# VectorE and ScalarE without a loop, and the first tile's layer 1 in plain fp32

## The chip, the cores and the metric

The kernel runs on one core of one Trainium2 chip. The metric is device time in microseconds (us) of one execution, as the median of several. TensorE does the matrix products into PSUM, VectorE and ScalarE read PSUM and SBUF, GpSimd adds and gathers rows, and SyncE issues the other DMAs.

## The reference

A tower of a recommender model for 512 samples. Each sample has 32 ids; each picks a row of 32 numbers from a table of its own, which gives e[b, f, d]. Two layers of a compressed interaction network follow, then a small perceptron:

```python
x0 = prev = e                                   # (512, 32, 32)
for W in (filter_0, filter_1):                  # (32*32, 128), (32*128, 128)
    z = einsum('bhd,bmd->bhmd', x0, prev).reshape(b, h * m, d)
    prev = relu(einsum('bpd,pn->bnd', z, W)); outs.append(prev)
z = sum(concatenate(outs, axis=1), axis=-1)     # (512, 256)
h = concatenate([z, dense_ctx], axis=1)         # (512, 272)
h = relu(h @ W_top1 + b_top1); h = relu(h @ W_top2 + b_top2)
y = h @ W_top3                                  # (512, 1)
```

## The kernel before

**Tiles.** A tile is 128 samples (a block) by four of the 32 values of d: 512 columns. There are 32 tiles (`NT`), taken in pairs -1 to 15 by a function `pair_of_tiles(pair)` that each engine has; a tile goes through 16 steps s. Work of layer 2 of tile t stands beside work of layer 1 of tile t + 1 and staging of tile t + 2. Constants such as `PRODUCT = [20, 23, 19, 24, 16]` say at which place a piece stands: place 16 to 31 is step 0 to 15 of the tile before its own, a place under 16 lies one tile earlier still.

**Layer 1** of a tile multiplies x by five shifts of itself over the fields (j = 0 to 4). ScalarE stages the tile (L483), TensorE transposes it (L862), ScalarE copies the result (L501), and SyncE makes the shifted copies by DMA. VectorE multiplies (`product1`, L683). Shifts 0 and 1 go into a plain fp32 matmul (L917). Shifts 2, 3 and the short shift 4 are split: ScalarE rounds the product to fp32r (`round_z1`, `few_hi`), VectorE takes the remainder (`take_rest1` L691, `few_lo` L699), and TensorE adds hi x hi, hi x lo and lo x hi (L908 to L911, L902). The sums lie in the PSUM bank acc1. ScalarE's relu rounds them (L522), VectorE takes the remainder of that (L715) and a sum (L312).

**Layer 2** (`mix`, L920) is 32 PSUM uses a tile, two a step, three fp32r matmuls each (L932 to L934), in six banks used in turn. Of a step's two uses VectorE multiplies one by x and adds it up in four instructions (`add_step`, L741 and L747), and ScalarE multiplies the other (`make_terms`, L541), whose terms GpSimd adds (L404). A bank is free when its reader has signalled.

**The first tile.** No DMA shifts it: VectorE copies it four times, shifted (`move_first`, L709), and TensorE transposes those copies into banks (L877). Ahead of that TensorE runs `WARM` warming matmuls (L886), whose result nobody reads, after the lookups in the small tables (L833). Weights are rounded before the first tile: ScalarE rounds w2 (L466), the parts of w1 (L469, L470), dense and w_dense (L472, L473); VectorE takes the remainders (L637 in four pieces, L652, L656), and those of dense in tile 1, step 1 (L644, L647).

**Loops.** On VectorE and ScalarE `over_pairs` writes out pairs -1, 0 and 15, and a hardware loop (`Fori`) runs pairs 1 to 14. TensorE has a loop of its own over pairs 1 to 14, GpSimd and SyncE have theirs.

Of the kernel before, what the change touches and what calls it, by code (L numbers as in the profile page):

```python
# [37 lines left out]
P = 128  # L38
# [17 lines left out]
J = 5  # L56
# [4 lines left out]
WARM = 6  # L61
# [53 lines left out]
def tower(nc, a, tables, out):  # L115
    small = [k_tiles(table) for table in tables if table.shape[0] <= SMALL_ROWS]
    most = max(small)
    with ExitStack() as ctx:
# [53 lines left out]
        terms = sb("terms", [P, TERMS, ED, HG, N2])  # L172
        acc4_p = sb("acc4_p", [P, 2, ED, HG, N2])
# [25 lines left out]
        def whole_z1(tile, j):  # L199

            if j == 2:
                return acc1[:]
            return (x_bank if due(tile) else first_x_bank)[:]
# [21 lines left out]
        s_moved = sem("s_moved")  # L225
# [236 lines left out]
        def _(act):  # L462
# [5 lines left out]
            act.wait_ge(s_w1, 1)  # L468
            nc.scalar.activation(w_few[:], w1[0:FEW, J - 1], ACT.Copy).then_inc(s_w_few_hi, 1)  # L469
            nc.scalar.activation(w1_hi[:], w1[:, WHOLE:J - 1], ACT.Copy).then_inc(s_w1_hi, 1)  # L470
            act.wait_ge(s_dense_in, DENSE_IN)
            nc.scalar.activation(dense_f[:], dense[:], ACT.Copy).then_inc(s_dense_hi, 1)  # L472
            nc.scalar.activation(w_dense_f[:], w_dense[:], ACT.Copy).then_inc(s_dense_hi, 1)  # L473
# [29 lines left out]
            def few_hi(tile):  # L503

                act.wait_ge(s_z_few, tile + 1)
                if due(tile):
                    act.wait_ge(s_l1, J * tile)
                nc.scalar.activation(few[:], acc1[0:FEW], ACT.Copy).then_inc(s_few_hi, 1)  # L508

            def round_z1(tile, j):  # L510

                act.wait_ge(s_z1[j], tile + 1)
                if due(tile):
                    act.wait_ge(s_l1, J * (tile - 1) + j + 1)
                nc.scalar.activation(z1_hi[:, j - WHOLE], whole_z1(tile, j), ACT.Copy).then_inc(
                    s_z1_hi[j], 1)
# [28 lines left out]
            def pair_of_tiles(pair):  # L545
                for p in range(2):
                    for s in range(STEPS):
                        for tile, its_pair, par in layer1_work(pair, p, s, STAGE):
                            stage(tile, its_pair, par)
                        for tile, its_pair, par in layer1_work(pair, p, s, SCALE):  # L550
                            copy_scale(tile, its_pair, par)
                        for tile, _, par in layer1_work(pair, p, s, X_REP):
                            copy_x(tile, par)
                        for tile, _, _ in layer1_work(pair, p, s, FEW_HI):
                            few_hi(tile)
                        for j in Z1_HI:
                            for tile, _, _ in layer1_work(pair, p, s, Z1_HI[j]):
                                round_z1(tile, j)
# [5 lines left out]
            over_pairs(act, pair_of_tiles)  # L564
# [19 lines left out]
        def _(dve):  # L584
# [56 lines left out]
            def rests_of_dense():  # L641
# [9 lines left out]
            dve.wait_ge(s_w_few_hi, 1)  # L651
            nc.vector.tensor_tensor(w_few[2 * F:], w1[2 * F:FEW, J - 1],  # L652
                                    w_few[2 * F:].bitcast(F32), ALU.subtract).then_inc(
                                        s_w_few, 1)
            dve.wait_ge(s_w1_hi, 1)
            nc.vector.tensor_tensor(w1_lo[:], w1[:, WHOLE:J - 1], w1_hi[:].bitcast(F32),  # L656
                                    ALU.subtract).then_inc(s_w1_lo, 1)
            for n in range(G // 2 - 1):
                rest_of_w2(n)
            dve.wait_ge(s_zeroed, 2)  # L660

            def product1(tile, j):

                few_rows = j == J - 1
                rows = slice(0, FEW if few_rows else P)
                if due(tile):
                    shifted, x = rolled[rows, j], x_bank[rows]
                    dve.wait_ge(s_rolled[j], 16 * (1 if few_rows else Q) * tile)
                    if few_rows:
                        dve.wait_ge(s_few, tile)  # L670
                        dve.wait_ge(s_sum1, tile)
                    elif j < WHOLE:
                        dve.wait_ge(s_l1, J * (tile - 1) + j + 1)
                else:
                    shifted, x = banks_rolled[j][rows], x_first[rows]
                    dve.wait_ge(s_x_rep, 1)
                    dve.wait_ge(s_first[j], 1)
                if j == 2:
                    dve.wait_ge(s_few, tile + 1)
                if j == 3:  # L680
                    dve.wait_ge(s_z1[1], tile + 1)
                dest = acc1[rows] if few_rows else z1[:, j] if j < WHOLE else whole_z1(tile, j)
                nc.vector.tensor_tensor(dest, shifted, x, ALU.mult).then_inc(  # L683
                    s_z_few if few_rows else s_z1[j], 1)

            def take_rest1(tile, j):

                dve.wait_ge(s_z1_hi[j], tile + 1)
                if due(tile):
                    dve.wait_ge(s_l1, J * (tile - 1) + j + 1)  # L690
                nc.vector.tensor_tensor(z1_lo[:, j - WHOLE], whole_z1(tile, j),  # L691
                                        z1_hi[:, j - WHOLE].bitcast(F32),
                                        ALU.subtract).then_inc(s_z1_lo[j], 1)

            def few_lo(tile):

                dve.wait_ge(s_few_hi, tile + 1)
                part = few[F:2 * F]
                nc.vector.tensor_tensor(part, acc1[F:2 * F], part.bitcast(F32),  # L699
                                        ALU.subtract).then_inc(s_few, 1)  # L700

            def move_first():

                dve.wait_ge(s_staged, 1)
                for j in range(J - 1):
                    of_d = staged[:, 0].rearrange("p d q f -> p d (q f)")
                    moved = bass.AP(tensor=of_d.tensor, offset=of_d.offset + Q * j,
                                    ap=[list(step) for step in of_d.ap[:2]] + [[1, Q], [1, F]])
                    nc.vector.tensor_copy(rolled[:, j].rearrange("p (d q f) -> p d q f", d=TD, q=Q),  # L709
                                          moved).then_inc(s_moved, 1)  # L710
# [56 lines left out]
            def sum_relu2(tile, pair, par):  # L767
                if not isinstance(tile, int) or tile < NT - 1:
# [15 lines left out]
            def pair_of_tiles(pair):  # L784
                for p in range(2):
                    tile = 2 * pair + p
                    for s in range(STEPS):
# [5 lines left out]
                        for u, _, _ in layer1_work(pair, p, s, FEW_LO):  # L793
                            few_lo(u)
                        for j in Z1_LO:
                            for u, _, _ in layer1_work(pair, p, s, Z1_LO[j]):
                                take_rest1(u, j)
# [6 lines left out]
                        if isinstance(tile, int) and tile == 1 and s == 1:  # L804
                            rests_of_dense()
                        if isinstance(tile, int) and tile == NT - 2 and s == 1:
                            add_blocks_done()
                        if isinstance(tile, int) and tile == NT - 1 and s == 1:
# [8 lines left out]
            rest_of_w2(G // 2 - 1)  # L817
            over_pairs(dve, pair_of_tiles)
# [6 lines left out]
        def _(pe):  # L825
# [28 lines left out]
            def transposes(tile, p):  # L854
# [3 lines left out]
                if live(tile):  # L858
                    pe.wait_ge(s_x_rep, tile + 2)
                    pe.wait_ge(s_z1_lo[3], tile + 2)  # L860
# [6 lines left out]
            def first_rolled(j):  # L867

                for d in range(TD):
                    if j < J - 1:  # L870
                        rows, of_d = P, rolled[:, j, P * d:P * (d + 1)]
                        pe.wait_ge(s_moved, j + 1)
# [8 lines left out]
            def first_layer1():  # L881
# [6 lines left out]
                first_rolled(J - 1)  # L888
                for j in range(J - 1):
                    first_rolled(j)  # L890
                pe.wait_ge(s_w1, 1)
                layer1(0, 0)
                transposes(-1, 1)
                pe.wait_ge(s_w1_lo, 1)
                pe.wait_ge(s_w_few, 1)
                for j in range(1, J):
                    layer1(0, j)

            def layer1(tile, j):
# [5 lines left out]
                if j >= WHOLE:  # L905
                    i = j - WHOLE
                    pe.wait_ge(s_z1_hi[j], tile + 1)
                    nc.tensor.matmul(acc1[:], w1_hi[:, i], z1_hi[:, i], start=False, stop=False)  # L908
                    nc.tensor.matmul(acc1[:], w1_lo[:, i], z1_hi[:, i], start=False, stop=False)  # L909
                    pe.wait_ge(s_z1_lo[j], tile + 1)  # L910
# [4 lines left out]
                if j == 0:  # L915
                    pe.wait_ge(s_z1_lo[2], tile + 1)
# [162 lines left out]
```

## Time and profile before

| | us |
|---|---|
| median of 3 runs | 940.49 (939.66 to 941.11) |
| the profiled execution | 940.06 |
| its span, from the first to the last instruction | 938.2 |

The profile is of one execution. Engines are PE (TensorE), PEld (its weight loads), DVE (VectorE), ACT (ScalarE), POOL (GpSimd) and SP (SyncE); L683 is line 683. A row in order of time gives the start, the duration, the engine and line, what is written from what, and in brackets how long the engine stood idle before and what ended that. "issue" means that nothing which the profile shows ended it. Rows with x4 are four instructions merged. TensorE's clock is given as a share of the full one.

### The profile page before, as it was taken

To read this page: it belongs to the slowest core of one execution; us is meant where nothing else is said; L and a number is where in the kernel's file an instruction comes from. 1 tells how busy PE (TensorE), PEld (TensorE's weight loads), DVE (VectorE), ACT (ScalarE), POOL (GpSimd) and SP (SyncE) were. 2 spreads that over 40 slices of the span, in tenths; PEclk is the share of its full clock that TensorE was granted. 3 is DMA by queue.
4 is the path that set the end of the run, shared out by engine and by line. 5 is a ranking of instruction groups with operands and counts; after the bars stand their busy time and mean duration, and the time that the engine had idled before them with its cause. 6 is when DMAs were issued, how large, how long until landed. Compare 5 with 4: busy or idle time off the path is not lost.

```text
span 938.2 us, 18854 instructions
## 1 busy us (share of the span) xinstructions
PE 893.8 (95%) x3664; PEld 669.4 (71%) x3664; DVE 801.4 (85%) x2452; ACT 700.6 (75%) x2289; POOL 733.2 (78%) x408
## 2 busy tenths in 40 slices
PE   4699999999999999999999999999999999999998
PEld 2376777776768777676877767677776767777674
DVE  6689987988989798898979889897988989798992
ACT  2377887787878778787878878787887878788773
POOL 6758888877988888897988889888777777767771
PEclk9899999999999999999999999999999999999999
DMA  8022221111222211122221112222111121211100
GB/s 312 13 57 57 57 57 51 34 43 42 57 57 56 54 34 45 40 56 57 56 56 34 44 39 56 57 56 56 32 42 34 53 55 53 54 34 42 32 1 0
DMA packets 34088, 48.40 MB, mean 52 GB/s; under 512 B 11201, under 2 KB 13809, under 8 KB 33874
## 3 DMA queue, kind: packets, MB, share of 16 engines
q1 hardware_dynamic: 30322, 45.76, 17.2%
q0 software_dynamic: 3680, 1.89, 1.2%
q14 instruction: 80, 0.66, 0.2%
q8 instruction: 6, 0.10, 0.0%
HBM read 9.00 MB, written 0.00 MB: 10 GB/s over the span
## 4 chain that ended last, share of the span: by engine, by line
PE 85%; DVE 9%; issue 5%; DMA 1%; DVEq 1%; ACT 0%; SPq 0%
PE bank L932 24%; PE bank L934 22%; PE bank L933 22%; PE acc L917 6%; DVE small_rows L747 4%; PE acc L908 2%; PE acc L909 2%; PE acc L911 2%; PE x_bank L862 1%; DVE small_rows L741 1%; PE acc L902 1%; PE bank L995 1%; DMA k_of_sb<-in_k_of 1%; PE bank L833 1%; DVE rolled L612 1%
## 5 line engine op out<-in xcount | busy, mean ns | idle before, releaser
L404 POOL TENSOR_TENSOR acc_p<-acc_p,terms 128x1024 f32<-128x1024 f32 x223 | 535.9, 2403 | 146.5 <-ACT terms L541 143.0
L541 ACT ACTIVATE terms<-bank,scale 128x128 f32<-128x128 f32 x1792 | 508.6, 390 | 131.4 <-PE bank L934 124.7
L747 DVE SCALAR_TENSOR_TENSOR small_rows<-bank,scale,small_rows 128x128 f32<-128x128 f32 x1920 | 535.8, 343 | 65.1 <-PE bank L934 63.8
L932 PE MATMUL bank<-w_hi,cur_hi 128*128 128x512 f32 x1024 | 436.3, 426 | 20.7 <-DVE small_rows L747 19.3
L934 PE MATMUL bank<-w_hi,cur_lo 128*128 128x512 f32 x1024 | 404.9, 395 | 0.0
L933 PE MATMUL bank<-w_lo,cur_hi 128*128 128x512 f32 x1024 | 404.8, 395 | 0.0
L932 PEld LDWEIGHTS bank<-w_hi,cur_hi 128*128 128x128 f32 x1024 | 192.4, 188 | 100.7 <-DVE small_rows L747 49.0
L933 PEld LDWEIGHTS bank<-w_lo,cur_hi 128*128 128x128 f32 x1024 | 192.7, 188 | 55.3 <-issue 14.8
L934 PEld LDWEIGHTS bank<-w_hi,cur_lo 128*128 128x128 f32 x1024 | 192.4, 188 | 46.2
L541 ACT ACTIVATE acc_p<-bank,scale 128x128 f32<-128x128 f32 x256 | 72.8, 371 | 10.1 <-PE bank L934 10.1
L683 DVE TENSOR_TENSOR acc<-rolled,x_bank 96x512 f32<-96x512 f32 (+1 forms) x62 | 42.5, 686 | 39.1 <-issue 37.2
L917 PE MATMUL acc<-z,w 128*128 128x512 f32 x128 | 68.3, 616 | 5.7 <-DVE z_lo L691 4.9
L376 POOL DMA_INDIRECT next_rows<-in_tbl,next_ids x64 | 61.4, 959 | 10.3 <-issue 3.0
L376 POOL DMA_INDIRECT rows<-in_tbl,ids_sb x51 | 52.3, 1026 | 16.5 <-issue 9.4
L416 POOL TENSOR_TENSOR acc<-small_rows 128x512 f32<-128x512 f32 x31 | 40.7, 1312 | 6.1 <-DVE small_rows L747 5.6
L312 DVE SCALAR_TENSOR_TENSOR sum<-acc,sum 128x512 f32 (+1 forms) x64 | 44.8, 699 | 0.0
L410 POOL TENSOR_TENSOR small_rows<-acc_p 128x512 f32<-128x512 f32 x31 | 41.0, 1323 | 1.5 <-POOL next_ids L386 0.4
L683 DVE TENSOR_TENSOR z<-rolled,x_bank 128x512 f32<-128x512 f32 x62 | 42.0, 678 | 0.0
L483 ACT ACTIVATE staged<-rows 128x512 f32 (+1 forms) x32 | 38.5, 1203 | 0.7 <-POOLq L437 0.7
L508 ACT ACTIVATE few<-acc 96x512 fp32r<-96x512 f32 x32 | 19.1, 598 | 26.5 <-DVE acc L683 26.5
L741 DVE TENSOR_SCALAR small_rows<-bank,scale 128x128 f32<-128x128 f32 x128 | 38.3, 339 | 0.5 <-PE bank L934 0.5
L917 PEld LDWEIGHTS acc<-z,w 128*128 128x128 f32 x128 | 23.1, 192 | 16.2 <-issue 12.0
(94 smaller groups left out, 486.5 us busy)
## 6 DMA issues: line engine op xcount, KB each, us to landing
rolled<-x_rep SPq DMA_DIRECT2D x496, 64.0 KB, 2.1
rolled<-x_rep SPq DMA_DIRECT2D x31, 192.0 KB, 2.6
w<-in_w SPq DMA_DIRECT2D x1, 2048.0 KB, 12.8
w_top_sb<-in_w_top SPq DMA_DIRECT2D x2, 512.0 KB
next_rows<-in_tbl,next_ids POOLq DMA_INDIRECT x64, 2.4
small_ids<-in_small_ids SPq DMA_DIRECT2D x1, 832.0 KB, 4.9
rows<-in_tbl,ids_sb POOLq DMA_INDIRECT x51, 2.7
small_rows<-in_small_rows SPq DMA_DIRECT2D x1, 704.0 KB, 9.2
```

What stands on the lines that cost most here:

```text
L312: return eng.scalar_tensor_tensor(out=part, in0=src, scalar=0.0, in1=part, op0=ALU.max, op1=ALU.add)
L376: nc.gpsimd.indirect_dma_start(out=dest[:, f, :], out_offset=None, in_=tables[f], in_offset=bass.IndirectOffsetOnAxis(ap=of_ids[:, f:f + 1 ...
L404: nc.gpsimd.tensor_tensor(acc4_p[:, par], acc4_p[:, par], terms[:, place], ALU.add).then_inc(s_added_p, 1)
L410: nc.gpsimd.tensor_tensor(halves[:, par, ED:], acc4_p[:, par, :, 0:2], acc4_p[:, par, :, 2:4], ALU.add).then_inc(s_folded, 1)
L541: last = nc.scalar.activation(dest[:, c, hh], bank[:, N2 * hh:N2 * (hh + 1)], ACT.Copy, scale=scale[:, par, h, d:d + 1])
L683: nc.vector.tensor_tensor(dest, shifted, x, ALU.mult).then_inc(s_z_few if few_rows else s_z1[j], 1)
L741: nc.vector.tensor_scalar(total, src, x_h, None, ALU.mult).then_inc(s_added_v, 1)
L747: nc.vector.scalar_tensor_tensor(out=total, in0=src, scalar=x_h, in1=total, op0=ALU.mult, op1=ALU.add).then_inc(s_added_v, 1)
L917: nc.tensor.matmul(acc1[:], w1[:, j], z1[:, j], start=j == 0, stop=False).then_inc(s_l1, 1)
L932: nc.tensor.matmul(bank[:], hi, w2_hi[:, g], start=True, stop=False)
L933: nc.tensor.matmul(bank[:], hi, w2_lo[:, g], start=False, stop=False)
L934: nc.tensor.matmul(bank[:], lo, w2_hi[:, g], start=False, stop=True).then_inc(s_mixed, 1)
```

## The change

VectorE's and ScalarE's `over_pairs` now calls `pair_of_tiles` for each pair from -1 to 15 in Python, so that their programs are written out with constants in the waits; the loops of TensorE, GpSimd and SyncE stay. Tile 0's layer 1 takes five plain fp32 matmuls: its products go into `z1_first`, a part of the buffer of terms that is not yet in use, in the order 4, 2, 0, 1, 3, and its roundings and remainders go away. The roundings of w1, dense and w_dense move into tile 0 on ScalarE (steps 1, 5 and 7). VectorE takes one remainder of w2 in front of the first tile, two behind its products, the last in tile 0, step 5; the remainders of w1 in tile 0, step 3; those of dense in tile 1, step 5. Each shifted copy has a semaphore of its own, and there are four warming matmuls in place of six.

```diff
-WARM = 6
+WARM = 4
+FIRST_ORDER = [4, 2, 0, 1, 3]
...
+        z1_first = terms[:, 0:J * COLS // (ED * HG * N2) + 1].rearrange(
+            "p t c k n -> p (t c k n)")[:, 0:J * COLS].rearrange("p (j c) -> p j c", j=J)
...
-        def over_pairs(eng, pair_of_tiles):
-
-            pair_of_tiles(-1)
-            pair_of_tiles(0)
-            with eng.Fori(1, LAST) as pair:
+        def over_pairs(pair_of_tiles):
+
+            for pair in range(-1, LAST + 1):
                 pair_of_tiles(pair)
-            pair_of_tiles(LAST)
...
+                        if (pair, p, s) == (0, 0, 1):
+                            round_w1()
+                        if (pair, p, s) == (0, 0, 5):
+                            round_dense()
+                        if (pair, p, s) == (0, 0, 7):
+                            round_w_dense()
                         if live(2 * pair + p):
                             make_terms(2 * pair + p, p, s)
...
-            for n in range(G // 2 - 1):
-                rest_of_w2(n)
+            rest_of_w2(0)
...
+                done = s_z_few if few_rows else s_z1[j]
+                if not due(tile):
                     dve.wait_ge(s_x_rep, 1)
                     dve.wait_ge(s_first[j], 1)
+                    nc.vector.tensor_tensor(z1_first[rows, j], banks_rolled[j][rows],
+                                            x_first[rows], ALU.mult).then_inc(done, 1)
+                    return
...
                         if live(tile):
                             add_step(tile, p, s)
-                        if isinstance(tile, int) and tile == 1 and s == 1:
+                        if tile == -1 and s == 11:
+                            rest_of_w2(1)
+                            rest_of_w2(2)
+                        if tile == 0 and s == 3:
+                            rests_of_w1()
+                        if tile == 0 and s == 5:
+                            rest_of_w2(3)
+                        if tile == 1 and s == 5:
                             rests_of_dense()
...
             move_first()
-            rest_of_w2(G // 2 - 1)
-            over_pairs(dve, pair_of_tiles)
+            over_pairs(pair_of_tiles)
...
                 transposes(-2, 0)
-                first_rolled(J - 1)
-                for j in range(J - 1):
+                for j in FIRST_ORDER:
                     first_rolled(j)
                 pe.wait_ge(s_w1, 1)
-                layer1(0, 0)
-                transposes(-1, 1)
-                pe.wait_ge(s_w1_lo, 1)
-                pe.wait_ge(s_w_few, 1)
-                for j in range(1, J):
-                    layer1(0, j)
+                for n, j in enumerate(FIRST_ORDER):
+                    few_rows = j == J - 1
+                    rows = slice(0, F if few_rows else P)
+                    pe.wait_ge(s_z_few if few_rows else s_z1[j], 1)
+                    nc.tensor.matmul(acc1[:], w1[rows, j], z1_first[rows, j], start=n == 0,
+                                     stop=n == J - 1).then_inc(s_l1, 1)
+                    if n == 1:
+                        transposes(-1, 1)
...
                 if j >= WHOLE:
                     i = j - WHOLE
-                    pe.wait_ge(s_z1_hi[j], tile + 1)
+                    if not due(tile - 1):
+                        pe.wait_ge(s_w_few, 1)
+                        pe.wait_ge(s_w1_lo, 1)
+                    pe.wait_ge(s_z1_hi[j], tile)
```

## Rows read from the trace of the kernel before

**Rows 1.** The page, part 1 (busy us) and part 4 (chain by engine).

```profile
PE 893.8 (95%) x3664; PEld 669.4 (71%) x3664; DVE 801.4 (85%) x2452; ACT 700.6 (75%) x2289; POOL 733.2 (78%) x408
...
PE 85%; DVE 9%; issue 5%; DMA 1%; DVEq 1%; ACT 0%; SPq 0%
```

**Rows 2.** Table of waits, VectorE: us in total, times, longest.

```profile
DVE acc L683 <- issue: 37.2, 13, 2.9
```

**Rows 3.** VectorE in order of time, tiles 0 to 4, step 10.

```profile
65.64 1.13 DVE L747 SCALAR_TENSOR_TENSOR small_rows<-bank,scale,small_rows 128x128 f32<-128x128 f32 x4 [0.38 <-PE bank L934]
...
94.68 1.13 DVE L747 SCALAR_TENSOR_TENSOR small_rows<-bank,scale,small_rows 128x128 f32<-128x128 f32 x4 [0.38 <-PE bank L934]
...
120.92 1.13 DVE L747 SCALAR_TENSOR_TENSOR small_rows<-bank,scale,small_rows 128x128 f32<-128x128 f32 x4 [0.36 <-PE bank L934]
...
147.07 1.13 DVE L747 SCALAR_TENSOR_TENSOR small_rows<-bank,scale,small_rows 128x128 f32<-128x128 f32 x4 [0.36 <-PE bank L934]
...
159.60 0.69 DVE L683 TENSOR_TENSOR acc<-rolled,x_bank 96x512 f32<-96x512 f32 x1 [2.89 <-issue]
...
175.54 1.13 DVE L747 SCALAR_TENSOR_TENSOR small_rows<-bank,scale,small_rows 128x128 f32<-128x128 f32 x4 [0.38 <-PE bank L934]
```

**Rows 4.** VectorE in order of time, in tiles 0 and 1.

```profile
58.63 0.68 DVE L691 TENSOR_TENSOR z_lo<-acc,z_hi 128x512 fp32r<-128x512 f32 x1
...
77.95 1.87 DVE L644 TENSOR_TENSOR dense_f<-dense_sb,dense_f 32x512 fp32r<-32x512 f32 x1
79.85 1.67 DVE L647 TENSOR_TENSOR w_dense_f<-w_dense,w_dense_f 32x512 fp32r<-32x512 f32 x1
```

**Rows 5.** TensorE in order of time, behind a jump of VectorE's loop.

```profile
161.38 0.50 PE L932 MATMUL bank<-w_hi,cur_hi 128*128 128x512 f32 x1 [1.17 <-DVE small_rows L747]
```

**Rows 6.** One stretch: its us, engines' busy us, TensorE's clock, DMA.

```profile
155.00:160.00 5.00, 5.00 (x23) 3.86 (x21) 2.11 (x8) 3.27 (x13) 4.58 (x3) 1.00 0.46 127
```

**Rows 7.** ScalarE in order of time, at the start.

```profile
29.87 1.10 ACT L483 ACTIVATE staged<-rows 128x512 f32<-128x512 f32 x1 [0.73 <-POOLq L437]
31.72 0.60 ACT L501 ACTIVATE x_first<-bank 128x512 f32<-128x512 f32 x1 [0.74 <-PE bank L862]
```

**Rows 8.** TensorE in order of time, at the start.

```profile
24.10 5.31 PE L886 MATMUL acc<-w,ident_sb 128*128 128x512 f32 x12
31.02 0.66 PE L862 MATMUL bank<-ident_sb,staged 128*128 128x128 f32 x4 [1.61 <-ACT staged L483]
...
32.37 1.97 PE L877 MATMUL bank<-ident_sb,rolled 128*128 128x128 f32 x16 [0.25 <-DVE rolled L709]
39.21 2.04 PE L917 MATMUL acc<-z,w 128*128 128x512 f32 x2 [4.88 <-DVE z_lo L691]
...
45.57 0.40 PE L902 MATMUL acc<-few,w_few 96*128 96x512 f32 x1
47.39 0.50 PE L932 MATMUL bank<-w_hi,cur_hi 128*128 128x512 f32 x1 [1.41 <-DVE cur_lo L715]
```

**Rows 9.** VectorE in order of time, at the start.

```profile
27.83 0.28 DVE L652 TENSOR_TENSOR w_few<-w,w_few 32x128 fp32r<-32x128 f32 x1 [0.37 <-ACT w_few L469]
...
28.48 3.49 DVE L637 TENSOR_TENSOR w_lo<-w,w_hi 128x1024 fp32r<-128x1024 f32 x3
31.89 1.48 DVE L709 COPY rolled<-staged 128x512 f32<-128x512 f32 x4
...
34.42 0.68 DVE L683 TENSOR_TENSOR acc<-bank,x_first 96x512 f32<-96x512 f32 x1
```

**Rows 10.** The chain in order of time, in tile 3.

```profile
141.06 0.86 PE acc L917 x2
```

**Rows 11.** TensorE in order of time, in tile 0.

```profile
59.46 1.10 PE L917 MATMUL acc<-z,w 128*128 128x512 f32 x2
```

**Rows 12.** One stretch of the start, columns as in rows 6.

```profile
38.00:39.00 1.00, 0.00 (x0) 0.00 (x0) 1.00 (x3) 1.00 (x2) 0.88 (x1) 0.51 0.12 16
```

More of the change, by code:

```diff
@@ L197, in tower, with whole_z1 @@
         banks_rolled, first_x_bank = banks[0:J], banks[J]
[L199 to L203, printed above, removed]
+        def whole_z1(j):
+            return acc1[:] if j == 2 else x_bank[:]
         s_ids = sem("s_ids")
@@ L224, in tower @@
         s_x_rep = sem("s_x_rep")
-        s_moved = sem("s_moved")
+        s_moved = [sem(f"s_moved{j}") for j in range(J - 1)]
         s_small_ids = sem("s_small_ids")
@@ L467, in _, with round_w1, round_dense, round_w_dense @@
                     s_w2_hi, 1)
[L468 to L473, printed above, removed]
+            def round_w1():
+                act.wait_ge(s_w1, 1)
+                nc.scalar.activation(w_few[:], w1[0:FEW, J - 1], ACT.Copy).then_inc(s_w_few_hi, 1)
+                nc.scalar.activation(w1_hi[:], w1[:, WHOLE:J - 1], ACT.Copy).then_inc(s_w1_hi, 1)
+            def round_dense():
+                act.wait_ge(s_dense_in, DENSE_IN)
+                nc.scalar.activation(dense_f[:], dense[:], ACT.Copy).then_inc(s_dense_hi, 1)
+            def round_w_dense():
+                act.wait_ge(s_dense_in, DENSE_IN)
+                nc.scalar.activation(w_dense_f[:], w_dense[:], ACT.Copy).then_inc(s_dense_hi, 1)
             def stage(tile, pair, p):
@@ L505, in few_hi @@
                 act.wait_ge(s_z_few, tile + 1)
[L506 to L507 removed]
+                act.wait_ge(s_l1, J * tile)
                 nc.scalar.activation(few[:], acc1[0:FEW], ACT.Copy).then_inc(s_few_hi, 1)
@@ L681, in product1 @@
+                if few_rows:
+                    dve.wait_ge(s_sum1, tile)
+                    dest = acc1[rows]
+                elif j < WHOLE:
+                    dve.wait_ge(s_l1, J * (tile - 1) + j + 1)
+                    dest = z1[:, j]
+                elif j == 2:
+                    dve.wait_ge(s_few, tile)
+                    dest = whole_z1(j)
+                else:
                     dve.wait_ge(s_z1[1], tile + 1)
-                dest = acc1[rows] if few_rows else z1[:, j] if j < WHOLE else whole_z1(tile, j)
@@ L683, in product1 @@
-                nc.vector.tensor_tensor(dest, shifted, x, ALU.mult).then_inc(
-                    s_z_few if few_rows else s_z1[j], 1)
+                    dest = whole_z1(j)
+                nc.vector.tensor_tensor(dest, rolled[rows, j], x_bank[rows], ALU.mult).then_inc(
+                    done, 1)
             def take_rest1(tile, j):
[L688 to L691, printed above, removed]
+                dve.wait_ge(s_z1_hi[j], tile)
@@ L692, in take_rest1 @@
+                dve.wait_ge(s_l1, J * tile)
+                nc.vector.tensor_tensor(z1_lo[:, j - WHOLE], whole_z1(j),
                                         z1_hi[:, j - WHOLE].bitcast(F32),
@@ L695, in few_lo @@
             def few_lo(tile):
-                dve.wait_ge(s_few_hi, tile + 1)
+                dve.wait_ge(s_few_hi, tile)
                 part = few[F:2 * F]
@@ L704, in move_first @@
                 dve.wait_ge(s_staged, 1)
-                for j in range(J - 1):
+                for j in FIRST_ORDER[1:]:
                     of_d = staged[:, 0].rearrange("p d q f -> p d (q f)")
@@ L767, in sum_relu2 @@
             def sum_relu2(tile, pair, par):
-                if not isinstance(tile, int) or tile < NT - 1:
+                if tile < NT - 1:
                     dve.wait_ge(s_folded, 2 * (tile + 1))
@@ L859, in transposes @@
                     pe.wait_ge(s_x_rep, tile + 2)
-                    pe.wait_ge(s_z1_lo[3], tile + 2)
+                    pe.wait_ge(s_z1_lo[3], tile + 1)
                 for d in range(TD):
@@ L915, in layer1 @@
                 if j == 0:
-                    pe.wait_ge(s_z1_lo[2], tile + 1)
+                    pe.wait_ge(s_z1_lo[2], tile)
                 nc.tensor.matmul(acc1[:], w1[:, j], z1[:, j], start=j == 0,
```

59 lines of the change are left out of this document (25 added, 34 removed).

## The prediction

> **What bounds the kernel now.** The page comes first: its chain of work that ended last lies on TensorE for 85% of the span, with VectorE at 9% and "issue" at 5% [rows 1]. "Issue" is time in which an engine waited for nothing that the profile shows, so I look for it in the table of waits. One row holds nearly all of it outside TensorE: VectorE, at the product that opens a tile (L683), waits 37.2 us in 13 pieces [rows 2]. VectorE's loop over pairs 1 to 14 jumps back 13 times, and 13 of the first products carry the wait, so each jump costs VectorE some 2.9 us.
>
> What that does to TensorE is read from VectorE's order of time, at one and the same place of six successive tiles (the group of four in step 10 at which VectorE has caught up and waits for TensorE) [rows 3]. From tile 2 to tile 3 the place comes 147.07 - 120.92 = 26.15 us later: no jump, and TensorE sets the pace. From tile 1 to 2 it is 26.24 us; this stretch crosses the border of a pair into the loop by falling into it, without a jump. From tile 3 to 4 it is 175.54 - 147.07 = 28.47 us, with the jump in front of the product at 159.60. So a jump is worth 28.47 - 26.15 = 2.32 us to the kernel, and VectorE absorbs the rest of its 2.9 us. From tile 0 to tile 1 it is 94.68 - 65.64 = 29.04 us, which is 2.9 us too much for another reason: the two dense remainders (1.87 and 1.67 us) in tile 1 [rows 4].
>
> TensorE's row tells the same. Some 1.1 us after VectorE's product started it begins a matmul at 161.38 after 1.17 us of idleness that VectorE's adding ended [rows 5]. TensorE's own loop stays in the change, so its jump must be priced: that jump lies near 156 us, and in the stretch from 155 to 160 us TensorE is busy for 5.00 of 5.00 us [rows 6]. It shows no stall there, and nothing new can come to light when VectorE's goes.
>
> Ahead of the first mix (47.39 us) a chain runs through all engines; it is costed below [rows 7 to 9].
>
> **VectorE's loop written out.** 13 jumps x 2.32 us = 30.2 us. The bounds: 0, if straight code stalls as often, and 13 x 2.9 = 37.7 us, VectorE's whole wait; I take the measured step of the pace, because TensorE runs both neighbouring tiles at 26.15 us without a gap. The two tiles also say that the other engines can hold that pace. ScalarE's jump I cost at nothing: the order of time has no such wait on it, and what ScalarE loses there is covered by waits for TensorE. If that cover were short, it would show at the same border and at most at VectorE's price, 2.32 us for each of 13.
>
> The Trainium skill ("Runtime: NRT & Kernel Launch", section "Instruction fetch mechanics") says that code is prefetched in sequence and that a taken branch to a target outside the window waits for a fetch. By that rule VectorE's 13 waits go, but each jump of TensorE's loop could owe one as well; the trace agrees on VectorE and shows none on TensorE (5.00 of 5.00 us busy), so the sum goes by the trace.
>
> **The start.** ScalarE stages tile 0 at 29.87, when GpSimd's signal (L437) comes, and not because its roundings held it [rows 7]; taking them away in front moves nothing. TensorE's first transposes start at 31.02 as before [rows 8]. They run at 1.97 / 16 = 0.123 us each, so 24 of them (4 for x, 20 for the five shifts) end at 31.02 + 2.95 = 33.97, if none waits. Their inputs: VectorE's copies began at 31.89, held by three remainders of w2 [rows 9]; now only one of these stands in front, so they start at staging's end, 30.97, at 1.48 / 4 = 0.37 us each. The first is done at 31.4 where TensorE wants it at 32.0, the last at 32.5. The x copy ends at 31.72 + 0.60 = 32.32 [rows 7]. VectorE's five products then run from 32.55 at about 0.62 us each and end near 35.7. Before, the first product began only at 34.42 [rows 9], and the waits for rounding and remainder pushed TensorE's first matmul of layer 1 to 39.21 [rows 8].
>
> TensorE's layer 1 is now five plain matmuls. At the higher clock one takes 0.86 us [rows 10]; five and the four transposes of tile 1 make 4.3 + 0.49 = 4.8 us, from 33.97 to 38.8, and the products stay ahead of it (the last is wanted at 37.9). About 0.17 us more pass until the last result is out (0.40 us recorded against a pitch of 0.23). From the last matmul's end to the first mix it is 47.39 - 45.97 = 1.42 us [rows 8], which is unchanged: the remainder of the relu waits behind two remainders of w2 that end near 38.0, in time. So the first mix starts near 40.35 instead of 47.39: 7.0 us. Bounds: nothing, if TensorE runs all of it at half clock (below), and 9.2 us, if layer 1 were limited only by the products' end at 35.7 plus one matmul with its 0.17 us and the same 1.42 us.
>
> **Tile 0 takes what was moved.** VectorE gets the remainders of w1 after step 3 (28.48 - 27.83 = 0.65 us) and one remainder of w2 after step 5 (3.49 / 3 = 1.16 us) [rows 9]. Behind them in VectorE's order stands the remainder z_lo of step 6, for which TensorE's layer 1 waits. In the trace it ends at 58.63 + 0.68 = 59.31, and TensorE takes it at 59.46 [rows 4, 11]: no slack. So all 1.8 us are on the path. Bounds: 0 and 1.8. ScalarE's three roundings there (some 1.6 us) I cost at nothing: ScalarE waits for TensorE or VectorE in every tile; uncovered they would add 1.6.
>
> **Tile 1.** The dense remainders move from step 1 to step 5. They cost 2.9 us now. I leave this as it is; between -2.9 us, if the later place has slack for all of it, and +0.7 (their whole 3.6 us). Two fewer warming matmuls save nothing, since TensorE waits for staging behind them either way. The end of the kernel is untouched.
>
> **Sum.** 938.2 - 30.2 - 7.0 + 1.8 = 902.8 us of span. The profiled execution took 940.06, 1.86 us more than its span, so 904.7; the median of the runs is 0.43 us above that execution, and by that it becomes 905.1 us, which is the forecast.
>
> **Rivals.**
> 1. The clock falls in the longer gap. TensorE's granted clock went to half near 38.0 [rows 12], in a stretch in which it had stood still since the last transpose (34.34) [rows 8]. With four warming matmuls in place of six (5.31 / 6 = 0.89 us each) the gap in front of the transposes grows from 1.6 us, behind which the clock was still whole, to 3.4 us. If it falls there, 24 transposes take about 0.21 us each (+2.2) and perhaps one matmul at half rate (+0.9): 907.3 to 908.2; all five at half, as 2.04 us for the pair of records at 39.21 shows [rows 8], would be +6.5, 911.6. The Trainium skill ("TensorE: Matmul & The Clock Gate", section "HAM oscillation — how this bites in real kernels") warns of gaps of this kind and speaks against the shorter warm-up; no row here has a gap of just this length. 14%.
> 2. GpSimd or ScalarE becomes the bound at the faster pace. GpSimd is busy for 78% of the span [rows 1], and each tile becomes 1.15 us shorter on average. Against it: tiles 2 and 3 ran at 26.15 with gathers in them. Where a block of rows is moved, a microsecond or two could be lost, twice: 907 to 909. 7%.
> 3. A jump's stall stays in every pair: TensorE's own loop owes one that VectorE's wait hides today, or straight code stalls once for each pair. The loop then gains nothing: 905.1 + 30.2 = 935.3. For it: the two loops jump within a few microseconds of each other. Against it: the full stretch from 155 to 160 us [rows 6], in which TensorE's jump lies ahead of VectorE's wait. 4%.
> 4. Slower: straight code of VectorE is fetched so late that a stall of 2.32 us falls into every tile, 31 of them: 905.1 + 71.9 = 977. It decides from (30.2 + 5.2) / 2.32 = 15.3, so from 16 stalls on. For it: VectorE's code becomes many times as long. Against it: no such wait in any straight stretch. 3%.
> 5. The moved remainders are hidden, or the dense ones cost less in step 5: 902 to 903.3. 12%.
>
> **How the numbers follow.** My forecast has 60%, by itself 903.5 to 906.5. Rivals 1, 2 and 5 lie at 902 to 909 but for the far end of 1, so 901.5 to 909.5 leaves out the two stalls and some tails, under 2 in 10. About 0.2%, 1.9 us, is what can be told from no change. Only rival 4 is slower: 3%. Same: 1%. Faster: 96%.
>
> **What would show it.** The wait of L683 for "issue" gone from the table; the step-10 places 26.15 us apart from tile 2 to tile 29; the first mix at 40 to 41 us; TensorE's clock at 1.00 from the transposes on; VectorE's remainders in tile 0 and a place of tile 1 some 29 us behind tile 0's. A wait for "issue" spread over many lines of VectorE, TensorE's loop showing a gap of its own, or transposes at 0.21 us would prove me wrong.

## The result and the profile after

The changed kernel takes 909.77 us (median; 908.92 to 910.99) against 940.36 for the kernel before on the same chip, a ratio of 0.9676 with an interval of 0.9659 to 0.9692. It is faster, by 30.6 us; forecast were 35.4 us, and 909.77 lies just above the range's upper end, 909.5. The profiled execution took 909.40 us with a span of 907.6, against the 902.8 that the sum gave: 4.8 us are missing.

The page of the changed kernel: busy time and instructions by engine, then the chain that ended last.

```profile
PE 878.3 (97%) x3659; PEld 673.7 (74%) x3659; DVE 805.2 (89%) x2449; ACT 697.2 (77%) x2286; POOL 736.5 (81%) x408
...
PE 90%; DVE 5%; POOL 2%; issue 1%; DMA 0%; ACT 0%; DVEq 0%; POOLq 0%; ACTq 0%
```

"Issue" has fallen from 5% to 1% [rows 1]. The table of VectorE's waits (us in total, times, longest) says the same: the row of the first product (now L702) for "issue", 37.2 us before [rows 2], is gone. The wait for TensorE leads, and the first product waits 2.2 us in all, for a transfer.

```profile
DVE small_rows L765 <- PE bank L964: 69.5, 124, 1.6
...
DVE acc L702 <- DMA rolled<-x_rep: 2.2, 2, 1.9
```

VectorE in order of time: the remainders in tiles 0 and 1, and the place in step 10 that [rows 3] followed, for tiles 0 to 4 and 30.

```profile
48.71 2.10 DVE L668 TENSOR_TENSOR w_few<-w,w_few 32x128 fp32r<-32x128 f32 x1
50.84 0.42 DVE L672 TENSOR_TENSOR w_lo<-w,w_hi 128x256 fp32r<-128x256 f32 x1
...
53.85 1.57 DVE L651 TENSOR_TENSOR w_lo<-w,w_hi 128x1024 fp32r<-128x1024 f32 x1
55.35 0.68 DVE L709 TENSOR_TENSOR z_lo<-acc,z_hi 128x512 fp32r<-128x512 f32 x1
...
62.35 1.13 DVE L765 SCALAR_TENSOR_TENSOR small_rows<-bank,scale,small_rows 128x128 f32<-128x128 f32 x4 [0.38 <-PE bank L964]
...
80.83 2.02 DVE L658 TENSOR_TENSOR dense_f<-dense_sb,dense_f 32x512 fp32r<-32x512 f32 x1
82.87 2.72 DVE L661 TENSOR_TENSOR w_dense_f<-w_dense,w_dense_f 32x512 fp32r<-32x512 f32 x1
...
93.98 1.13 DVE L765 SCALAR_TENSOR_TENSOR small_rows<-bank,scale,small_rows 128x128 f32<-128x128 f32 x4 [0.36 <-PE bank L964]
...
120.12 1.13 DVE L765 SCALAR_TENSOR_TENSOR small_rows<-bank,scale,small_rows 128x128 f32<-128x128 f32 x4 [0.36 <-PE bank L964]
...
146.25 1.13 DVE L765 SCALAR_TENSOR_TENSOR small_rows<-bank,scale,small_rows 128x128 f32<-128x128 f32 x4 [0.36 <-PE bank L964]
...
172.38 1.13 DVE L765 SCALAR_TENSOR_TENSOR small_rows<-bank,scale,small_rows 128x128 f32<-128x128 f32 x4 [0.36 <-PE bank L964]
...
854.21 1.13 DVE L765 SCALAR_TENSOR_TENSOR small_rows<-bank,scale,small_rows 128x128 f32<-128x128 f32 x4 [0.38 <-PE bank L964]
```

From tile 1 on the places stand 26.14, 26.13 and 26.13 us apart, also across the border from tile 3 to 4, where the jump was. From tile 0 to 1 it is 31.63 us.

TensorE in order of time: the start, tile 0, and tile 1.

```profile
25.03 5.00 PE L912 MATMUL acc<-w,ident_sb 128*128 128x512 f32 x8
30.57 0.66 PE L888 MATMUL bank<-ident_sb,staged 128*128 128x128 f32 x4 [0.54 <-ACT staged L491]
...
31.50 1.91 PE L903 MATMUL bank<-ident_sb,rolled 128*128 128x128 f32 x16
...
35.79 2.74 PE L921 MATMUL acc<-terms,w 128*128 128x512 f32 x6
39.94 0.50 PE L962 MATMUL bank<-w_hi,cur_hi 128*128 128x512 f32 x1 [1.41 <-DVE cur_lo L733]
...
53.05 0.47 PE L962 MATMUL bank<-w_hi,cur_hi 128*128 128x512 f32 x1 [2.60 <-DVE small_rows L765]
...
56.17 1.10 PE L947 MATMUL acc<-z,w 128*128 128x512 f32 x2 [1.50 <-DVE z_lo L709]
...
86.46 2.04 PE L947 MATMUL acc<-z,w 128*128 128x512 f32 x2 [3.90 <-DVE z_lo L709]
```

GpSimd in order of time beside those remainders; the row at 82.43 is the second of the two adds that run on from 79.87.

```profile
48.24 2.41 POOL L402 TENSOR_TENSOR acc_p<-acc_p,terms 128x1024 f32<-128x1024 f32 x1
51.97 2.38 POOL L402 TENSOR_TENSOR acc_p<-acc_p,terms 128x1024 f32<-128x1024 f32 x1 [1.31 <-ACT terms L547]
...
79.87 2.42 POOL L402 TENSOR_TENSOR acc_p<-acc_p,terms 128x1024 f32<-128x1024 f32 x1
82.43 2.62 POOL L402 TENSOR_TENSOR acc_p<-acc_p,terms 128x1024 f32<-128x1024 f32 x1
```

And stretches of tile 1 (us; busy us of PE, PEld, DVE, ACT, POOL; TensorE's granted clock; DMA's busy share and GB/s).

```profile
84.00:85.00 1.00, 0.00 (x0) 0.00 (x0) 1.00 (x1) 0.00 (x0) 1.00 (x1) 1.00 0.00 0
...
86.00:87.00 1.00, 0.54 (x1) 0.50 (x2) 1.00 (x4) 0.00 (x0) 0.98 (x2) 0.50 0.02 8
...
89.00:90.00 1.00, 1.00 (x5) 0.77 (x5) 0.93 (x3) 0.00 (x0) 0.00 (x0) 0.86 0.00 0
```

The difference of the two spans, piece by piece (the places of before from [rows 3] and [rows 8]; tile 30's place lay at 884.91 there):

| piece | before | after | change | forecast |
|---|---|---|---|---|
| to the first mix | 47.39 | 39.94 | -7.45 | -7.0 |
| first mix to tile 0's place | 18.25 | 22.41 | +4.16 | +1.8 |
| tile 0's to tile 1's place | 29.04 | 31.63 | +2.59 | 0 |
| tile 1's to tile 30's place | 790.23 | 760.23 | -30.00 | -30.2 |
| from there to the end | 53.29 | 53.39 | +0.1 | 0 |

So the loop and the start came as forecast, and the 4.8 us are lost in tiles 0 and 1. The lost time lies at the moved remainders. w_few took 0.28 us at the start of the kernel before [rows 9] and takes 2.10 in tile 0; the dense remainders took 1.87 and 1.67 us in step 1 [rows 4] and take 2.02 and 2.72 in step 5. Set against GpSimd's rows, each slow one ends a fixed time behind an add: w_few at 50.81, 0.16 us after the add that ended at 48.24 + 2.41 = 50.65; w2's at 55.42, 1.07 after 54.35; dense_f at 82.85, 0.56 after 82.29; w_dense_f at 85.59, 0.54 after 85.05. These are the remainders' own lengths (0.28, 1.21, 0.68, 0.68 where nothing disturbs them) less 0.12 to 0.14 us each. They look as if they only began when the add ended.

**Theory A.** A VectorE instruction that reads both of its inputs from SBUF stands until GpSimd's running add is done; in tile 1 TensorE's clock also falls behind the longer stand. **Rival B:** these shapes are slow at these places, whatever GpSimd does. **Rival C:** transfers slow them; against it, the DMA share is 0.00 in the stretches from 53 to 55 and from 82 to 86 us, in which w2's remainder and w_dense_f stand. **Rival D:** the straight code or the plain first tile costs tiles 0 and 1 something of its own.

### The profile page after: what moved, and what is told of

It reads as the page before. It is cut to its first block, busy times and chain, and to the rows that moved or that the text cites. A ratio compares the mean times of both kernels' runs of the same rounds, so it can differ in the third digit from the quotient of the medians.

```text
span 907.6 us, 16247 instructions
## 1 busy us (share of the span) xinstructions
PE 878.3 (97%) x3659; PEld 673.7 (74%) x3659; DVE 805.2 (89%) x2449; ACT 697.2 (77%) x2286; POOL 736.5 (81%) x408
## 4 chain that ended last, share of the span: by engine, by line
PE 90%; DVE 5%; POOL 2%; issue 1%; DMA 0%; ACT 0%; DVEq 0%; POOLq 0%; ACTq 0%
PE bank L962 25%; PE bank L963 25%; PE bank L964 25%; PE acc L947 6%; DVE small_rows L765 2%; POOL rows L374 2%; PE acc L941 2%; PE acc L938 2%; PE acc L939 2%; PE x_bank L888 1%; PE acc L929 1%; PE bank L1025 1%; PE acc L921 1%; DVE small_rows L759 0%; DVE w L838 0%
## 5 line engine op out<-in xcount | busy, mean ns | idle before, releaser
L962 PE MATMUL bank<-w_hi,cur_hi 128*128 128x512 f32 x1024 | 431.0, 421 | 6.3 <-DVE small_rows L765 4.9
L947 PE MATMUL acc<-z,w 128*128 128x512 f32 x124 | 64.5, 602 | 5.5 <-DVE z_lo L709 5.4
L310 DVE SCALAR_TENSOR_TENSOR sum<-acc,sum 128x512 f32<-128x512 f32 x64 | 48.0, 750 | 0.0
L702 DVE TENSOR_TENSOR acc<-rolled,x_bank 96x512 f32<-96x512 f32 (+1 forms) x62 | 42.4, 683 | 2.2 <-DMA rolled<-x_rep 2.2
L491 ACT ACTIVATE staged<-rows 128x512 f32<-128x512 f32 x32 | 39.2, 1224 | 4.9 <-POOLq L435 4.9
L408 POOL TENSOR_TENSOR small_rows<-acc_p 128x512 f32<-128x512 f32 x31 | 41.1, 1326 | 1.6 <-POOL next_ids L384 0.4
L702 DVE TENSOR_TENSOR z<-rolled,x_bank 128x512 f32<-128x512 f32 x62 | 41.9, 676 | 0.0
L938 PE MATMUL acc<-z_hi,w_hi 128*128 128x512 f32 x62 | 26.8, 433 | 0.0
```

The source lines that it names most:

```text
L310: return eng.scalar_tensor_tensor(out=part, in0=src, scalar=0.0, in1=part, op0=ALU.max, op1=ALU.add)
L408: nc.gpsimd.tensor_tensor(halves[:, par, ED:], acc4_p[:, par, :, 0:2], acc4_p[:, par, :, 2:4], ALU.add).then_inc(s_folded, 1)
L702: nc.vector.tensor_tensor(dest, rolled[rows, j], x_bank[rows], ALU.mult).then_inc(done, 1)
L947: nc.tensor.matmul(acc1[:], w1[:, j], z1[:, j], start=j == 0, stop=False).then_inc(s_l1, 1)
L962: nc.tensor.matmul(bank[:], hi, w2_hi[:, g], start=True, stop=False)
```

## The experiments

**The loop alone.** The kernel before, with the pairs of VectorE and ScalarE written out.

```diff
-            pair_of_tiles(-1)
-            pair_of_tiles(0)
-            with eng.Fori(1, LAST) as pair:
+            for pair in range(-1, LAST + 1):
                 pair_of_tiles(pair)
-            pair_of_tiles(LAST)
```

> The kernel before with VectorE's and ScalarE's programs written out, and nothing else. By the step that I measured, 13 jumps x 2.32 us, it takes 940.4 - 30.2 = 910 us, VectorE's wait for "issue" at the first product is gone, and the first mix still starts near 47.4 us. If straight code stalls as well, or the loop of TensorE comes to light, it is 920 us or more. If the misses of the forecast (4.8 us too little gained) come from the loop and not from tiles 0 and 1, it is about 915 us.

910.39 us (ratio 0.9674, 0.9656 to 0.9692). That is 13 jumps at their forecast price, and almost the whole gain of the change. The loops of both engines were written out together; before, only VectorE's table of waits had a row for "issue" [rows 2], and ScalarE's had none.

**The first tile alone.** The changed kernel with the hardware loops back.

```diff
...
-            for pair in range(-1, LAST + 1):
-                pair_of_tiles(pair)
+            pair_of_tiles(-1)
+            pair_of_tiles(0)
+            with eng.Fori(1, LAST) as pair:
+                pair_of_tiles(pair)
+            pair_of_tiles(LAST)
...
```

> The changed kernel with both loops back over pairs 1 to 14. Theory A (VectorE's remainders with two SBUF inputs wait for GpSimd's add; the start gains 7.4 us, tile 0 loses 4.2 and the stretch from tile 0 to 1 another 2.6 against before): 940.4 - 7.4 + 4.2 + 2.6 = 940 us, nearly no gain. Rival (the moved remainders cost what they cost before, 1.8 us, and the rest was lost in the straight code): 940.4 - 7.4 + 1.8 = 935 us.

939.71 us (ratio 0.9983, 0.9971 to 0.9995): about 1 us instead of the 5.2 that the terms for the start and tile 0 promised. VectorE's table of waits has its "issue" row again:

```profile
DVE acc L705 <- issue: 38.4, 13, 3.0
```

The dense remainders take 2.02 and 2.72 us here too, with the loops in place: they are not the straight code's doing. In this profile w_few and w2's remainder meet GpSimd's adds at other moments, and take 1.22 us (from 50.86) and 2.48 us (from 55.12) instead of 2.10 and 1.57. They still end 0.14 us after the add that ends at 51.94 and 1.08 us after the one that ends at 56.52. So the lengths change, and the distance from the add's end stays.

**The dense remainders back in step 1 of tile 1.**

```diff
-                        if tile == 1 and s == 5:
+                        if tile == 1 and s == 1:
                             rests_of_dense()
```

> The changed kernel with the remainders of dense back in tile 1, step 1. Theory A: at step 1 they meet the end of one add of GpSimd and its two shorter folds, cost about 3.6 us as before instead of 4.8, TensorE stands still for less than 2 us at a time and its clock stays whole: step 10 of tile 1 lies 29 us behind that of tile 0 instead of 31.6, and the kernel takes 907 us. Rival B (they cost the same anywhere, being slow by their shape): no change, 909 to 910 us.

907.54 us (ratio 0.9642, 0.9625 to 0.9659). VectorE in order of time, the remainders and the places of tiles 0 and 1:

```profile
61.85 1.13 DVE L765 SCALAR_TENSOR_TENSOR small_rows<-bank,scale,small_rows 128x128 f32<-128x128 f32 x4 [0.38 <-PE bank L964]
...
74.17 1.88 DVE L658 TENSOR_TENSOR dense_f<-dense_sb,dense_f 32x512 fp32r<-32x512 f32 x1
76.08 1.68 DVE L661 TENSOR_TENSOR w_dense_f<-w_dense,w_dense_f 32x512 fp32r<-32x512 f32 x1
...
90.88 1.13 DVE L765 SCALAR_TENSOR_TENSOR small_rows<-bank,scale,small_rows 128x128 f32<-128x128 f32 x4 [0.36 <-PE bank L964]
```

29.03 us from place to place, the 29.04 of before. So in the profiled executions the move from step 1 to step 5 makes up the 2.59 us of the table; the medians are 2.2 us apart, and the intervals of the two ratios touch. Both durations are still more than twice 0.68. GpSimd in order of time says why:

```profile
73.07 2.42 POOL L402 TENSOR_TENSOR acc_p<-acc_p,terms 128x1024 f32<-128x1024 f32 x1
75.57 1.64 POOL L408 TENSOR_TENSOR small_rows<-acc_p 128x512 f32<-128x512 f32 x1
```

dense_f ends at 76.05, 0.56 us after the add, and w_dense_f at 77.76, 0.55 us after the fold behind it (L408, GpSimd's smaller add of one half of a finished sum to the other).

**The dense remainders with one input in PSUM**, at step 5 as in the change. They read a full bank in place of dense and w_dense, so the dense part of the result is another one.

```diff
+                dve.wait_ge(s_z1[2], 2)
+                dve.wait_ge(s_z1_hi[2], 2)
-                nc.vector.tensor_tensor(dense_f[F:2 * F], dense[F:2 * F],
+                nc.vector.tensor_tensor(dense_f[F:2 * F], acc1[F:2 * F],
...
-                nc.vector.tensor_tensor(w_dense_f[2 * F:], w_dense[2 * F:],
+                nc.vector.tensor_tensor(w_dense_f[2 * F:], acc1[2 * F:3 * F],
```

> The changed kernel, where the two remainders of dense subtract from a part of the PSUM bank acc1 instead of from dense and w_dense in SBUF: same place, same shape, same output, one SBUF input instead of two, and the dense part of the result is another. Theory A: each takes 0.7 us instead of 2.0 and 2.7, TensorE stands still for well under 1 us, its clock stays whole, the stretch from tile 0 to tile 1 is 26.5 us instead of 31.6, and the kernel takes 904.5 us. Rival B (slow by shape) or C (held up by DMA traffic at this place): durations of 2 us or more stay, 909 to 910 us.

905.45 us (ratio 0.9619, 0.9601 to 0.9638). VectorE's two remainders with tile 1's place behind them, and then GpSimd, both in order of time:

```profile
83.26 0.68 DVE L660 TENSOR_TENSOR dense_f<-acc,dense_f 32x512 fp32r<-32x512 f32 x1
83.98 0.69 DVE L663 TENSOR_TENSOR w_dense_f<-acc,w_dense_f 32x512 fp32r<-32x512 f32 x1
...
91.70 1.13 DVE L767 SCALAR_TENSOR_TENSOR small_rows<-bank,scale,small_rows 128x128 f32<-128x128 f32 x4 [0.36 <-PE bank L966]
```

```profile
82.30 4.93 POOL L402 TENSOR_TENSOR acc_p<-acc_p,terms 128x1024 f32<-128x1024 f32 x2
```

The same shapes at the same place take 0.68 us in the middle of two running adds; tile 1's place comes 26.92 us behind tile 0's (64.78). B and C fall for the dense pair: shape and place stayed, and no transfer was taken away.

**No adds in tiles 0 and 1.** The reverse: VectorE's program is untouched, and GpSimd leaves out the adds of two tiles.

```diff
+                if isinstance(tile, int) and tile < 2:
+                    pool.sem_inc(s_added_p, 1)
+                    return
                 place = TERMS_AT[(G - 1) * par + g - 1]
```

> The changed kernel, in which GpSimd leaves out its adds for tiles 0 and 1 (the sums of these two tiles are not computed in full); VectorE's program is word for word that of the changed kernel. Theory A (a remainder with two inputs in SBUF waits until GpSimd's running add ends): the remainder w_few takes 0.3 us instead of 2.10, the one of w2 behind it about 1.2 instead of 1.57, the two dense ones 0.7 each instead of 2.02 and 2.72; tile 0's place comes 20 to 20.5 us behind the first mix instead of 22.4, tile 1's 26.5 to 27 behind tile 0's instead of 31.6, TensorE's clock stays whole in tile 1, and the time is 902 to 904 us. Rival B (the remainders are slow by their shape or their place in the order): all durations as in the changed kernel, 909 to 910. Rival C (they are slowed by transfers): as B, since the transfers are the same.

902.27 us (ratio 0.9592, 0.9578 to 0.9607). VectorE in order of time:

```profile
49.10 0.28 DVE L671 TENSOR_TENSOR w_few<-w,w_few 32x128 fp32r<-32x128 f32 x1
49.42 0.43 DVE L675 TENSOR_TENSOR w_lo<-w,w_hi 128x256 fp32r<-128x256 f32 x1
52.43 1.21 DVE L654 TENSOR_TENSOR w_lo<-w,w_hi 128x1024 fp32r<-128x1024 f32 x1
60.56 1.12 DVE L768 SCALAR_TENSOR_TENSOR small_rows<-bank,scale,small_rows 128x128 f32<-128x128 f32 x4 [0.36 <-PE bank L967]
...
79.05 0.68 DVE L661 TENSOR_TENSOR dense_f<-dense_sb,dense_f 32x512 fp32r<-32x512 f32 x1
79.77 0.68 DVE L664 TENSOR_TENSOR w_dense_f<-w_dense,w_dense_f 32x512 fp32r<-32x512 f32 x1
87.49 1.12 DVE L768 SCALAR_TENSOR_TENSOR small_rows<-bank,scale,small_rows 128x128 f32<-128x128 f32 x4 [0.38 <-PE bank L967]
```

All five have their own lengths, with inputs in SBUF, at the same places. Tile 0's place stands 60.56 - 40.37 = 20.19 us behind this kernel's first mix, 1.94 more than before the change: the forecast's 1.8, now that no add is in the way. Tile 1's is 26.93 behind. In the stretches from 80 to 91 us TensorE's clock is 1.00 throughout. Beside w_few and the remainder behind it the DMA share is 0.40 to 0.55 (48 to 51 us), where the changed kernel had 0.34 to 0.48, so C falls for them too. Theory A holds for the dense pair with either side of the conflict taken away, and for w_few and w2's remainder with GpSimd's side taken away.

The Trainium skill ("SBUF — State Buffer", section "Who interferes with whom") states this as a rule: a VectorE instruction with two inputs in SBUF contends with a GpSimd instruction that reads SBUF, the ports that the two share are an exclusive lock, and the order of issue decides which of them blocks. The traces agree: 2.10 us against 0.28 for w_few, 2.02 and 2.72 against 0.68 for the dense pair.

**The remainders where VectorE waits anyway.** Those of w1 go before the staged copies, those of dense behind two remainders of w2 after the products, the last of w2 to the end of that same stretch; ScalarE's roundings return to the front.

```diff
...
             rest_of_w2(0)
+            rests_of_w1()
...
                             rest_of_w2(2)
-                        if tile == 0 and s == 3:
-                            rests_of_w1()
-                        if tile == 0 and s == 5:
+                            rests_of_dense()
+                        if tile == -1 and s == 15:
                             rest_of_w2(3)
-                        if tile == 1 and s == 5:
-                            rests_of_dense()
```

> The changed kernel with the same remainders at places where VectorE waits anyway and no add of GpSimd runs: those of w1 before the staged copies, those of dense and the last of w2 ahead of tile 0's place, the roundings back in front on ScalarE. Theory A (the misses are the locks and the missing slack of tiles 0 and 1, nothing else): w_few 0.3 us, dense 0.7 each, first mix still near 40, tile 0's place 18 to 18.5 us behind it, tile 1's 26.1 to 26.5 us behind that, clock whole in tile 1, 899 to 901 us. Rival (the straight code or the plain first tile itself costs tiles 0 and 1 the extra): the places stay 22 and 31 us apart, 907 to 910.

899.18 us (ratio 0.9561, 0.9548 to 0.9574). VectorE in order of time, one dense remainder and the places of tiles 0 and 1 (this kernel's first mix starts at 39.55):

```profile
37.16 0.68 DVE L656 TENSOR_TENSOR dense_f<-dense_sb,dense_f 32x512 fp32r<-32x512 f32 x1
...
57.68 1.13 DVE L764 SCALAR_TENSOR_TENSOR small_rows<-bank,scale,small_rows 128x128 f32<-128x128 f32 x4 [0.36 <-PE bank L960]
...
83.81 1.13 DVE L764 SCALAR_TENSOR_TENSOR small_rows<-bank,scale,small_rows 128x128 f32<-128x128 f32 x4 [0.36 <-PE bank L960]
```

dense_f has its own length. Tile 0's place stands 18.13 us behind the first mix (18.25 before the change) and tile 1's 26.13 us behind that, the pace of the steady tiles. Straight code and plain first tile cost these tiles nothing: D falls.

**The same, and two edits at the end.** The blocks' final adding goes from step 1 to step 10 of tile 30, and the reduction of the first layer's sums is cut in two.

```diff
-                        if tile == NT - 2 and s == 1:
+                        if tile == NT - 2 and s == 10:
...
-                        if tile == NT - 1 and s == 1:
+                        if tile == NT - 1 and s in (1, 6):
+                            half = slice(0, 2) if s == 1 else slice(2, 4)
...
```

> The kernel with the remainders in the gaps, and two edits at the end beside it: the blocks' final adding moves from step 1 to step 10 of tile 30, and the reduction of the first layer's sums is cut into two halves in steps 1 and 6 of tile 31. If what stands in the end part is on the path (28.3 us for the tile before the last against 26.1): 2 to 3 us less than without them, 897 to 898. If it is covered: the same, 899 to 901.

897.43 us (ratio 0.9543, 0.953 to 0.9556), the fastest here; its interval overlaps that of the kernel without the two edits, so 1.75 us is what the medians say, not more. Tile 30's place stands 844.43 - 818.30 = 26.13 us behind tile 29's, where it was 28.33.

Its profiled execution took 899.93 us, the longest of its five, and shows what the first rival feared. TensorE in order of time, and its clock (columns as above):

```profile
24.17 3.60 PE L909 MATMUL acc<-w,ident_sb 128*128 128x512 f32 x8
30.95 0.66 PE L885 MATMUL bank<-ident_sb,staged 128*128 128x128 f32 x4 [3.19 <-ACT staged L495]
...
32.21 3.25 PE L900 MATMUL bank<-ident_sb,rolled 128*128 128x128 f32 x16
...
41.99 0.50 PE L959 MATMUL bank<-w_hi,cur_hi 128*128 128x512 f32 x1 [1.41 <-DVE cur_lo L732]
```

```profile
32.00:33.00 1.00, 1.00 (x6) 1.00 (x5) 0.91 (x3) 1.00 (x2) 0.91 (x1) 0.50 0.07 16
```

**Six warming matmuls**, as before the change, in the changed kernel.

```diff
-WARM = 4
+WARM = 6
```

> The changed kernel with six warming matmuls, as before the change. If the shorter warm-up costs the clock (the first rival of the prediction): the transposes run at the whole clock in every execution and the time falls by 1 to 3 us. If it costs nothing: within 0.5 us of the changed kernel, or up to 1 us slower where two more warming matmuls delay the transposes.

911.56 us (ratio 0.9694, 0.9681 to 0.9708): no gain. The expectation allowed for a loss of up to 1 us; the medians are 1.8 us apart, but the intervals of the two ratios overlap, so no loss is certain. TensorE's rows of the start:

```profile
24.86 6.63 PE L912 MATMUL acc<-w,ident_sb 128*128 128x512 f32 x12
31.33 0.60 PE L888 MATMUL bank<-ident_sb,staged 128*128 128x128 f32 x4
...
40.65 0.50 PE L962 MATMUL bank<-w_hi,cur_hi 128*128 128x512 f32 x1 [1.41 <-DVE cur_lo L733]
```

The transposes run at the whole clock, but start only at 31.33, behind the warming, and the first mix comes 0.71 us later. The shorter warm-up is not what is missing.

## Why the prediction was right and where it failed

**The loop: right.** 13 jumps at the measured step of the pace gave -30.2; the pieces show -30.00, and the loop alone, median to median, -30.4 (940.82 to 910.39). The "six successive tiles" from which the step was read are the five places of tiles 0 to 4, which changes nothing in it. TensorE's table of waits has no row for "issue" after the change, and the 29 stretches between the places of tiles 1 and 30 take 26.2 us each on the mean, so the third and fourth rivals are out. GpSimd and ScalarE hold the pace of 26.13 us, so the second is out.

**The start: right, with some luck.** The first mix was forecast at 40.35 and came at 39.94. Of the difference 0.42 us is staging, which began at 29.45 instead of 29.87. The transposes (1.91 us for 16), the five matmuls and the 1.41 us behind them came within 0.2 us of what was worked out. That the clock was whole there was luck in part, as the first rival below shows.

**Tile 0: the term was mis-sized.** The step "So all 1.8 us are on the path" was right of the path, but the size was wrong. TensorE stands 2.60 us before 53.05, for VectorE's adding behind the remainders of w1, and 1.50 us before 56.17, where it takes z_lo 0.14 us after it ends: 4.10 us together. Only the second of these is the wait that the prediction named; the delay of the first reaches TensorE through a bank of the mixes. The durations came from the start, where GpSimd only gathers rows, and the remainders were moved to places where it adds. They take 2.10 + 0.42 + 1.57 = 4.09 us there, and the table shows +4.16. With the adds gone it is +1.94.

**Tile 1: the step "I leave this as it is" failed.** The forecast weighed only slack, from -2.9 to +0.7. But the pair itself grew from 3.57 us (first start to last end; 3.59 in the run with step 1) to 4.76, because two full adds run on there. Slack hardly differs between the two steps: 3.59 us cost 29.03 - 26.13 = 2.90 in step 1, and 1.41 us cost 0.79 in step 5 (the run with PSUM inputs), so 0.6 to 0.7 us are absorbed in either. The rest of the +2.59 is, by this reckoning, the clock. TensorE stood still for 3.90 us before 86.46, and the granted clock then was at the lower of its two levels until about 89.28 (0.50, and 0.86 as the mean from 89 to 90): 2.82 us at half rate lose an estimated 1.41. Together 3.90 + 1.41 = 5.31 of the 5.50 us by which the stretch exceeds 26.13.

What brings the clock down is not settled. TensorE stood 1.82 us behind the dense pair in the run with step 1, and its clock stayed whole. In the loop alone it stood 1.81 us behind the same pair in step 1, and there its clock was 0.50 from 85 to 87 us, and tile 1's place came 29.95 us behind tile 0's instead of 29.04. In tile 0 the changed kernel kept the whole clock behind its 2.60 us, while the run with PSUM inputs stood 2.98 us there and then ran at 0.50 from 56 to 60. So the 1.41 us are what this execution paid, and not a price of the stand.

The hint was in rows that the forecast rested on: dense_f, 32x512, took 1.87 us with two SBUF inputs [rows 4], and a 128x512 product or remainder with one in PSUM took 0.68 [rows 4, 9]. GpSimd's rows of the same trace have an add from 76.86 to 79.27 and a fold (L410) from 79.34 to 80.97, and the two dense remainders end at 79.82 and 81.52, 0.55 us after each. The forecast took 1.87 as the price of the instruction, when it was 0.68 and a wait.

**The first rival** named a real mechanism that this execution escaped. In the changed kernel's profile the gap before the transposes was 0.54 us and not 3.4, because the warming matmuls themselves ran partly at the lower clock (5.00 us for eight records, against 3.60 in the run with the two edits at the end). In that run, with a gap of 3.19 us, the transposes ran at the lower level (0.50), 16 of them took 3.25 us, and the first mix came at 41.99, 2.05 us later: near the +2.2 of the rival. The profile of the first tile alone has the same (a gap of 3.21 us, 2.84 us for the 16, the first mix at 41.95); in the five other profiles with four warming matmuls the transposes ran at the whole clock. Which of the two an execution gets was not controlled here, and no run isolates it.

**The fifth rival** (the moved remainders hidden, or the dense ones cheaper in step 5) did not come: the table has +4.16 and +2.59. Moving the remainders to where VectorE waits reached and passed its time: 899.18.

## What to carry to other kernels

An instruction that is moved is priced by what its neighbours on other engines do at the new place, not by its duration at the old one; a duration far above that of the same shape elsewhere can be a wait, and the trace's rows of the other engines at its end tell for what. VectorE's instructions with two SBUF inputs go where GpSimd computes nothing, or take one input from PSUM. A loop's jump is priced by the step of the pace that it causes, and that price held to 1% here.

## What the runs showed of the hardware

The conflict with GpSimd's add costs VectorE the rest of the add: 1.8 us on an instruction of 0.28 us. It is recorded as busy time and not as a wait. In the other direction it costs GpSimd less: in the kernel before, the two folds that began while dense_f and w_dense_f were still running (at 79.34 and 81.05) took 1.63 and 1.59 us; in the changed kernel the same two folds (at 76.08 and 77.45), with no remainder beside them, took 1.30 each. The add at 82.43, which began while dense_f was still running, took 2.62 us against 2.41 on the mean of its group. In the changed kernel's profile TensorE's clock was at the lower level for 2.8 us behind a stand of 3.90 us; stands of nearly the same length left it whole in one execution and not in another. And 13 taken jumps of VectorE's loop cost 30 us where those of TensorE's cost nothing that can be seen.
